# A graph kernel on one core: the sums of twelve of 49 blocks taken from gathered f16 rows instead of count panels

## The chip, the cores and the metric

The kernel runs on one core of one Trainium2 chip. The metric is the device time in microseconds (us) of one execution. Three executions of the kernel before gave 1780.34, 1781.81 and 1783.65 us; the median is 1781.81.

## The reference

There are 6,250 nodes of 128 features and 106,250 edges, sorted by their target `dst` (100,000 random ones and a loop for each node). Three layers of message passing come first, then one attention layer, each with a residual and a layer norm:

```
for l in range(3):
    m = concatenate([x[src], x[dst], edge_attr], axis=1)
    m = einsum('ef,hf->eh', m, Wm[l]) + bm[l]
    x = leaky_relu(segment_sum(m, dst), 0.01)
x = leaky_relu(x, 0.01);   x1 = layernorm(x_in + x)
h = x1 @ W;   e = leaky_relu(a_src[src] + a_dst[dst], 0.2)
alpha = exp(e - e_max[dst]) / denom[dst]
out = layernorm(x1 + segment_sum(alpha * h[src], dst) + bias)
```

A layer's sum over edges of `x[src]` is a product of a matrix of edge counts (source node by target node) with the rows of x. That sum is what the change is about.

## The kernel before

**Blocks and panels.** The nodes are padded to NB = 49 blocks of 128 (P). The counts of all edges into one block of targets are a panel: 128 partitions (the source within its block) by 49 x 128 f16 columns, 1.6 MB. Values are kept as pairs of f16, a high and a low half, so that their products are exact enough. GQ = 4: blocks 3, 7, ..., 47 (twelve, NJ = 12) have a special part in the attention stage already.

**Stage 1, prep (line 283 on).** The edge list is cut to windows, keys are built, the first layer's transformed rows `zs` (high and low half) are made.

**Stage 2, build (line 603 on), which is also layer 0.** For each panel o VectorE makes one-hot matrices in four batches (`one_hots`, lines 664 to 674: one instruction for the columns at L670, 1568 elements per partition, one for the rows at L672, 1024), and between them adds up the edge attributes (`ea_step`, L680 to L690) and finishes the block before the last (`add_up`, L700 to L706). TensorE multiplies the one-hots to counts in eight units of four matmuls (L746), ScalarE casts each unit to the f16 stage (L795), SyncE's queue stores the panel to DRAM (L654), and TensorE, ten units later, multiplies the staged panel with `zs` (49 matmuls of 256 columns, L760) to the block's sum. GpSimd gathers each panel's edge attributes by an indirect DMA (L640; it waits until the panel two before has been added up, L639) and in panels 4 to 15 also the edge ends of one special block (L643, 19 tiles of 128 edges, GT = 19).

**Stages 3 and 4, layers 1 and 2 (line 830 on).** ScalarE and VectorE split the new rows into `x_hi` and `x_lo` (L894, L1009), seven parts each. Then TensorE runs 13 groups: twelve of four panels and one of the last panel (`group`, L1183). A group is seven pieces (PC) of seven source blocks; for each block two matmuls, high and low (L1191, L1193), whose moving operand is 512 columns, a 128-wide slice of four panels. The pieces are read back from DRAM by SyncE's queue (L966); there is one buffer for each of the seven, so a piece of the next group is read as soon as TensorE has used this one. Between the pieces stand the node steps of the group before (`node_step`, L1170): degrees (L1135), the linear layer (L1144 to L1146), transposes (L1152), and in layer 2 two more (L1159, L1166). VectorE's share of them is `node_steps` (L1023), ScalarE's `take` (L903). GpSimd has nothing to do. The loops are hardware loops (Fori).

**Stage 5, attention (line 1517 on).** Its dense part reads three of each four panels. For the special blocks GpSimd gathers the 19 x 128 source rows straight from a table in DRAM by 228 indirect DMAs (L1651, 1036 bytes a row), and TensorE multiplies them with one-hot matrices of the edges (L1877). So the counts of the special blocks are used by layers 1 and 2 alone.

## Time and profile before

| | us |
|---|---|
| median of three executions | 1781.81 |
| the profiled execution's own time | 1780.12 |
| span of its profile, first to last instruction | 1778.4 |
| TensorE busy / VectorE busy / ScalarE busy / GpSimd busy | 1619.3 / 1177.8 / 910.7 / 371.5 |
| TensorE's mean granted clock, as a share of full speed | 0.96 |
| DMA traffic | 393.6 MB, 221 GB/s over the span |

The execution's own time lies 1.7 us above the span and 1.7 us below the median. Busy time of TensorE is modelled from pipelined matmuls, so the distance between the starts of two matmuls tells more than their length. One slice of the profile's strip is 44.5 us; the five stages can be told apart in it by the engine that is at 9 (VectorE in stage 2, TensorE alone in stages 3 and 4, TensorE and VectorE in stage 5).

### The profile page before, as it was taken

To read this page: it belongs to the slowest core of one execution; us is meant where nothing else is said; L and a number is where in the kernel's file an instruction comes from. 1 tells how busy PE (TensorE), PEld (TensorE's weight loads), DVE (VectorE), ACT (ScalarE), POOL (GpSimd) and SP (SyncE) were. 2 spreads that over 40 slices of the span, in tenths; PEclk is the share of its full clock that TensorE was granted. 3 is DMA by queue.
4 is the path that set the end of the run, shared out by engine and by line. 5 is a ranking of instruction groups with operands and counts; after the bars stand their busy time and mean duration, and the time that the engine had idled before them with its cause. 6 is when DMAs were issued, how large, how long until landed. Compare 5 with 4: busy or idle time off the path is not lost. (4 is left out here: it accounts for less than half of the span.)

```text
span 1778.4 us, 31214 instructions
## 1 busy us (share of the span) xinstructions
PE 1619.3 (91%) x11427; PEld 1116.1 (63%) x11427; DVE 1177.8 (66%) x2419; ACT 910.7 (51%) x1787; POOL 371.5 (21%) x334
## 2 busy tenths in 40 slices
PE   5499999999999799999979999998189999999995
PEld 4377777777777344444444444444078888888884
DVE  7899999999998201100022333333689999999996
ACT  3377777777776300000021111111479888888885
POOL 6222201000010000000000000000027666665660
PEclk9689999999999899999989999999589999999998
DMA  3166565656655887888569888982587766766661
GB/s 132 55 222 246 216 246 212 241 223 229 236 219 216 290 274 252 256 272 252 172 230 297 282 272 272 285 270 78 189 245 230 228 206 213 223 215 209 200 200 51
DMA packets 193010, 393.58 MB, mean 221 GB/s; under 512 B 11593, under 2 KB 171927, under 8 KB 186224
## 3 DMA queue, kind: packets, MB, share of 16 engines
q1 hardware_dynamic: 140756, 306.33, 50.7%
q0 software_dynamic: 19424, 66.16, 12.2%
q10 hardware_dynamic: 32700, 19.37, 3.6%
q8 instruction: 80, 1.31, 0.3%
q14 instruction: 50, 0.41, 0.1%
HBM read 296.88 MB, written 94.92 MB: 220 GB/s over the span
## 5 line engine op out<-in xcount | busy, mean ns | idle before, releaser
L1191 PE MATMUL wide<-l_piece,l_x_hi 128*128 128x512 f16 (+1 forms) x1274 | 460.9, 369 | 7.6 <-DMA l_piece<-counts 7.6
L1193 PE MATMUL wide<-l_piece,l_x_lo 128*128 128x512 f16 (+1 forms) x1274 | 460.3, 369 | 0.0
L1651 POOL DMA_INDIRECT acc<-weighted_rows,edge_pairs x196 | 230.6, 1177 | 906.0 <-DMA weighted_rows<-att_wh 768.4
L1856 PE MATMUL bank<-att_wh,shared 128*128 128x258 f16 x2352 | 396.4, 274 | 0.0
L795 ACT CAST count_stage<-wide 128x784 f16<-128x784 f32 x392 | 318.1, 813 | 140.1 <-PE wide L746 138.1
L1856 PE MATMUL wide<-att_wh,shared 128*128 128x258 f16 x1274 | 336.3, 275 | 38.6 <-DVE shared L1730 33.9
L1913 ACT ACTIVATE att_steps<-feat,att_steep_src 128x384 bf16<-128x384 f32 (+1 forms) x637 | 325.8, 589 | 30.6 <-DVE shared L1730 30.1
L760 PE MATMUL bank<-zs,count_stage 128*128 128x256 f16 x2401 | 334.0, 273 | 0.0
L1856 PEld LDWEIGHTS bank<-att_wh,shared 128*128 128x128 f16 x2352 | 230.6, 98 | 31.2
L760 PEld LDWEIGHTS bank<-zs,count_stage 128*128 128x128 f16 x2401 | 230.9, 97 | 26.2
L746 PE MATMUL wide<-shared 128*128 128x196 f16 x1568 | 206.8, 254 | 31.3 <-DVE shared L672 23.4
L1191 PEld LDWEIGHTS wide<-l_piece,l_x_hi 128*128 128x128 f16 x1274 | 125.5, 99 | 149.0 <-issue 21.7
L1193 PEld LDWEIGHTS wide<-l_piece,l_x_lo 128*128 128x128 f16 x1274 | 125.6, 99 | 138.4 <-issue 10.5
L670 DVE TENSOR_TENSOR shared<-edge_keys,iota_pairs 128x1568 f16<-128x1568 f16 x196 | 188.7, 963 | 1.3 <-issue 1.3
L746 PEld LDWEIGHTS wide<-shared 128*128 128x128 f16 x1568 | 133.1, 99 | 84.5 <-DVE shared L672 79.0
L1027 DVE TENSOR_TENSOR l_xd<-feat,wide 128x512 f32<-128x512 f32 (+1 forms) x26 | 17.0, 654 | 221.3 <-PE wide L1135 221.3
L1856 PEld LDWEIGHTS wide<-att_wh,shared 128*128 128x128 f16 x1274 | 123.4, 98 | 62.9 <-issue 30.5
L1730 DVE TENSOR_TENSOR shared<-shared,att_steps 128x1536 f16<-128x1536 f16 (+3 forms) x182 | 148.4, 815 | 12.0 <-PE bank L1856 9.7
L1733 DVE TENSOR_TENSOR shared<-shared 128x1536 f16<-128x1536 f16 (+3 forms) x182 | 149.9, 823 | 6.3
L640 POOL DMA_INDIRECT count_eg<-in_ea,first_edge x49 | 48.8, 995 | 427.6 <-DVE count_eas L690 403.7
L672 DVE TENSOR_TENSOR shared<-edge_keys,iota_pairs 128x1024 f16<-128x1024 f16 x196 | 133.1, 679 | 0.0
L1030 DVE SCALAR_TENSOR_TENSOR l_y<-wide,feat 128x512 f32<-128x512 f32 (+1 forms) x26 | 17.2, 661 | 138.3 <-ACT feat L917 138.3
(250 smaller groups left out, 1507.7 us busy)
## 6 DMA issues: line engine op xcount, KB each, us to landing
l_piece<-counts SPq DMA_DIRECT2D x168, 896.0 KB, 4.9
counts<-count_stage SPq DMA_DIRECT2D x49, 1568.0 KB, 7.0
shared<-counts SPq DMA_DIRECT2D x84, 672.0 KB, 4.4
weighted_rows<-att_wh SPq DMA_DIRECT2D x7, 906.5 KB, 12.0
table_h<-l_hrow ACTq DMA_DIRECT2D x12, 264.0 KB, 3.7
l_piece<-counts SPq DMA_DIRECT2D x14, 224.0 KB, 2.5
acc<-weighted_rows,edge_pairs POOLq DMA_INDIRECT x196, 3.8
shared<-in_x ACTq DMA_DIRECT2D x12, 256.0 KB, 5.9
```

The lines of the kernel that those rows point to most:

```text
L670: nc.vector.tensor_tensor(cols[:, v, :, :, :], key[:, 0, :, :].unsqueeze(2).to_broadcast([P, BG // 2, CW, 2]), iota2[:].unsqueeze(1).to_br ...
L672: nc.vector.tensor_tensor(lows[:, v, :, :, :], key[:, 1, :, :].unsqueeze(2).to_broadcast([P, BG // 2, P, 2]), iota2[:, 0:P, :].unsqueeze(1 ...
L746: mm = nc.tensor.matmul(wide[n % 2][:, g * 256:g * 256 + CW], lows[:, b % NV, m // 2, :, m % 2], cols[:, b % NV, m // 2, :, m % 2], start= ...
L760: mm = nc.tensor.matmul(got[:, 0:2 * D], stage[:, o % NS, b * P:(b + 1) * P], zs[:, b, :, :].rearrange("p k f -> p (k f)"), start=(b == 0) ...
L795: nc.scalar.copy(to[:, u, :, :, :], wide[n % 2][:].rearrange("p (g n) -> p g n", g=UG)[:, :, 0:CW].rearrange("p g (b w) -> p g b w", w=GW) ...
L1191: nc.tensor.matmul(bank[v][:, 0:n * P], x_hi[:, blk_h, :], moving, start=(blk_h == 0), stop=False)
L1193: mm = nc.tensor.matmul(bank[v][:, 0:n * P], x_lo[:, blk_h, :], moving, start=False, stop=(blk_h == NB - 1))
L1651: pool.indirect_dma_start(edge_row(i).bitcast(I32), None, wtab, bass.IndirectOffsetOnAxis(ap=gpairs[:, j, t, 0:1].bitcast(U32), axis=0)).t ...
L1730: nc.vector.tensor_tensor(pos, p_in, steps[:, s % NV, 0:n, 0:hn, :].rearrange("p s b n -> p s (b n)"), ALU.min).then_inc(pos_ready, 1)
L1733: nc.vector.tensor_tensor(masks[:, s % NV, 1, 0:n, 0:hn, :].rearrange("p s b n -> p s (b n)"), p_in, pos, ALU.subtract).then_inc(rest_read ...
L1856: mm = nc.tensor.matmul(bank[2 * (d + 1) + kind][:, 0:2 * HE], masks[:, s % NV, kind, d, h, :], wh[:, b, kind * 2 * HE:(kind + 1) * 2 * HE ...
L1913: st = nc.scalar.activation(steps[:, s % NV, 0:n, h, :], row_q, ACT.Relu, bias=steep_src[:, b:b + 1], scale=STEEP)
```

## The change

Twelve blocks (o = 3, 7, ..., 47; `LG`) get no count panel; the other 37 are `DENSE`. Their sums come from rows: the high and low f16 halves of a layer's rows (512 bytes a node) are stored to a table in DRAM (`ztab`, one for each layer, seven stores of 459 KB on SyncE's queue), GpSimd gathers the source rows of the block's edges from it, 19 indirect DMAs of 128 rows for each block and layer (228 in each of build, layer 1 and layer 2), and TensorE multiplies them with one-hot matrices made by one VectorE instruction for each block (128 x 2560 elements).

In the build the stores of `ztab[0]` stand at the end of SyncE's part of prep. GpSimd's order becomes: attribute gather of panel o+1, then in the first panel of four the edge ends of the next special block, in the second, third and fourth 6, 6 and 7 row gathers. The rows land in 20 places in tiles that are idle there. A special panel has no counting, no cast and no store.

In layers 1 and 2 the groups are cut as in the attention stage: group 0 holds blocks 0 to 2, group q the special block 4q-1 and the dense blocks 4q to 4q+2, group 12 blocks 47 and 48. The dense matmuls have 384 columns instead of 512. The special block's 2 x 19 matmuls (128 columns) stand in five parts after pieces 2 to 6; in group 1 all stand after piece 6. `rows16` is one buffer of 19 tiles: GpSimd overwrites a tile when the four-tile part it is in has been used. SyncE's queue reads group 0's pieces, then stores the table, then reads on. The hardware loops become straight code. `x_hi` and `x_lo` become one tile `x2`. The attention stage only counts its gather semaphores from another start. The core of the diff:

```diff
--- before.py
+++ after.py
@@ -70,11 +70,16 @@
...
+    LG = list(range(NJ))
+    DENSE = [o for o in range(NB) if (o + 1) % GQ or o // GQ not in LG]
+    EP = 4
+    NEP = -(-(GT + 1) // EP)
...
+    ztab = [nc.dram_tensor(f"rows_hi_lo_{l}", [NP, 2 * D], F16).ap() for l in range(3)]
...
+                    for c in range(PC):
+                        sp.wait_ge(z_lo, min(NR, -(-(c + 1) * PH // 2)))
+                        sp.dma_start(ztab[0][c * PH * P:(c + 1) * PH * P, :].rearrange("(k p) f -> p k f", p=P),
+                                     zs[:, c * PH:(c + 1) * PH, :, :].rearrange("p k h f -> p k (h f)")).then_inc(ztab_out, 16)
...
-                        for o in range(NPAN):
+                        def attributes(o):
                             if o >= 2:
                                 pool.wait_ge(eas_ready, o - 1)
                             pool.indirect_dma_start(eg[:, o % 2, :, :].rearrange("p s f -> p (s f)"), None, ea,
                                                     bass.IndirectOffsetOnAxis(ap=first_of[:, o:o + 1], axis=0)).then_inc(eg_got[o % 2], 16)
-                            if 4 <= o < 4 + NJ:
-                                pool.indirect_dma_start(gpairs[:, o - 4, :, :].rearrange("p t k -> p (t k)"), None, pairs,
-                                                        bass.IndirectOffsetOnAxis(ap=gidx[:, o - 4:o - 3], axis=0)).then_inc(pairs_in, 16)
+
+                        def edge_ends(j):
+                            pool.indirect_dma_start(gpairs[:, j, :, :].rearrange("p t k -> p (t k)"), None, pairs,
+                                                    bass.IndirectOffsetOnAxis(ap=gidx[:, j:j + 1], axis=0)).then_inc(pairs_in, 16)
+
+                        def edge_rows(g, tiles):
+                            for t in tiles:
+                                k = g * GT + t - len(homes)
+                                if k >= 0:
+                                    pool.wait_ge(edges_used, k // GT * NEP + k % GT // EP + 1)
+                                pool.indirect_dma_start(edge_row(g, t), None, ztab[0],
+                                                        bass.IndirectOffsetOnAxis(ap=gpairs[:, LG[g], t, 0:1].bitcast(U32), axis=0)
+                                                        ).then_inc(edge_got[t // EP], 16)
+
+                        attributes(0)
+                        edge_ends(0)
+                        for o in range(NPAN):
+                            if o + 1 < NPAN:
+                                attributes(o + 1)
+                            j, i = o // GQ, o % GQ
+                            if i == 0 and j < NJ:
+                                pool.wait_ge(pairs_in, 16 * (j + 1))
+                            if i == 0 and j + 1 < NJ:
+                                edge_ends(j + 1)
+                            if o == 1:
+                                pool.wait_ge(ztab_out, 16 * PC)
+                            if j in LG and i:
+                                edge_rows(LG.index(j), range(6 * i - 6, 6 * i if i < GQ - 1 else GT))
...
-                        for o in range(NPAN):
-                            sp.wait_ge(unit_taken, UN * (o + 1))
-                            sp.dma_start(counts[o], stage[:, o % NS, :]).then_inc(stored[o % NS], 16)
+                        for d, o in enumerate(DENSE):
+                            sp.wait_ge(unit_taken, UN * (d + 1))
+                            sp.dma_start(counts[o], stage[:, d % NS, :]).then_inc(stored[d % NS], 16)
...
-                        def one_hots(b):
-                            o, i, v = b // 4, b % 4, b % NV
+                        def one_hots(o, i):
+                            if o not in DENSE:
+                                if i == 1:
+                                    edge_onehots(o)
+                                return
+                            b = 4 * DENSE.index(o) + i
+                            v = b % NV
...
+                        def edge_onehots(o):
+                            g, j = gathered(o), o // GQ
+                            dve.wait_ge(pairs_in, 16 * (j + 1))
+                            nc.vector.tensor_tensor(gdl[:, j, 0:GT], gpairs[:, j, :, 1], base[:, o:o + 1].to_broadcast([P, GT]),
+                                                    ALU.subtract).then_inc(edge_local, 1)
+                            dve.wait_ge(edge_local, g + 2)
+                            if g:
+                                dve.wait_ge(edges_used, NEP * g)
+                            nc.vector.tensor_tensor(edge_mask, gdl[:, j, :].rearrange("p (t k) -> p t k", k=2).unsqueeze(2)
+                                                    .to_broadcast([P, (GT + 1) // 2, P, 2]),
+                                                    iota16[:].unsqueeze(1).to_broadcast([P, (GT + 1) // 2, P, 2]), ALU.is_equal
+                                                    ).then_inc(edge_hot, 1)
...
+                        def edge_sums(o, part, got):
+                            g = gathered(o)
+                            if part == 0:
+                                pe.wait_ge(edge_hot, g + 1)
+                            if part < NEP:
+                                pe.wait_ge(edge_got[part], 16 * min(EP, GT - part * EP) * (g + 1))
+                                tiles = range(part * EP, min(GT - 1, (part + 1) * EP))
+                            else:
+                                tiles = range(GT - 1, GT) if part == UN - 1 else range(0)
+                            if part == UN - 1:
+                                pe.wait_ge(eaT_ready, o + 1)
+                                nc.tensor.matmul(got[:, 0:D], eaT[:, o * P:(o + 1) * P], w0es[:], start=False, stop=False)
+                            for t in tiles:
+                                mm = nc.tensor.matmul(got[:, 0:2 * D], edge_mask[:, t // 2, :, t % 2], edge_row(g, t),
+                                                      start=(t == 0), stop=(t == GT - 1))
+                            if part < NEP - 1 or part == UN - 1:
+                                mm.then_inc(edges_used, 1)
+                            if part == UN - 1:
+                                pe.wait_ge(edges_used, NEP * (g + 1))
+                                pe.sem_inc(s_sum, 1)
...
+        at = NP + QP * D + (NP + P) // 2
+        rows16 = shared[:, at:at + GT * D].bitcast(F16).rearrange("p (t f) -> p t f", f=2 * D)
+        def of_quad(q):
+
+            a, z = (0 if q else 1), 1 + min(QP - 1, NB - GQ * q)
+            return a, z, slice((GQ * q - 1 + a) * P, (GQ * q - 1 + z) * P), slice(a * P, z * P)
+
+        def edges_of(q):
+            return LG.index(q - 1) if q - 1 in LG else None
+
+        def dense_from(q):
+
+            return 1 if q == 0 or edges_of(q) is not None else 0
...
-                x_hi, x_lo = (c1.enter_context(nc.sbuf_tensor(f"l{l}_{k}", [P, NB, D], F16)) for k in ("x_hi", "x_lo"))
-                xh, xl = (a[:].rearrange("p k f -> p (k f)") for a in (x_hi, x_lo))
+                x2 = c1.enter_context(nc.sbuf_tensor(f"l{l}_x_hi_lo", [P, NB, 2, D], F16))
...
-                        pool.sem_inc(s_tick, 1)
+                        if l == 0:
+                            pool.sem_inc(s_tick, 1)
+                        else:
+                            pool.wait_ge(ztab_out, 16 * PC * (l + 1))
+                            for g, j in enumerate(LG):
+                                n = l * len(LG) + g
+                                for t in range(GT):
+                                    if n:
+                                        pool.wait_ge(edges_used, NEP * (n - 1) + t // EP + 1)
+                                    pool.indirect_dma_start(rows16[:, t, :], None, ztab[l],
+                                                            bass.IndirectOffsetOnAxis(ap=gpairs[:, j, t, 0:1].bitcast(U32), axis=0)
+                                                            ).then_inc(edge_got[t // EP], 16)
...
+                            def take(q):
+
+                                Q = base_q + q
+                                a, z, at, w = of_quad(q)
+                                rows = slice((GQ * q - 1 + a) * P, (GQ * q - 1 + z) * P)
+                                act.wait_ge(used, (Q + 1) * PC)
+                                d = slice(dense_from(q) * P, z * P)
+                                if edges_of(q) is not None:
+                                    act.wait_ge(edges_used, NEP * (edge_count(l, q) + 1))
+                                    v = Q % 2
+                                    nc.scalar.activation(sums[:, v, 0:P], bank[7][:, v * P:(v + 1) * P], ACT.Copy, scale=unit[:, 3:4])
+                                nc.scalar.activation(sums[:, Q % 2, d], bank[Q % 2][:, d], ACT.Copy, scale=unit[:, 3:4]).then_inc(taken, 1)
                                 if last:
-                                    act.wait_ge(last_stored, 32 * (q + 1))
...
+                            read(0)
+                            for c in range(PC):
+                                sp.wait_ge(lo_ready, PC * fl + c + 1)
+                                sp.dma_start(ztab[l][c * PH * P:(c + 1) * PH * P, :].rearrange("(k p) f -> p k f", p=P),
+                                             x2[:, c * PH:(c + 1) * PH, :, :].rearrange("p k h f -> p k (h f)")).then_inc(ztab_out, 16)
+                            for q in range(1, NQA):
+                                read(q)
...
+                            for q in range(NQA + 1):
+                                if q < NQA and edges_of(q) is not None:
+                                    edge_onehots(q)
+                                if q:
+                                    node_steps(q - 1)
...
+                            def edge_sums(q, i):
+                                n, v = edge_count(l, q), (base_q + q) % 2
+                                if i == 0:
+                                    pe.wait_ge(edge_hot, n + 1)
+                                last_t = min(GT, (i + 1) * EP)
+                                pe.wait_ge(edge_got[i], 16 * (last_t - i * EP) * (n + 1))
+                                for t in range(i * EP, last_t):
+                                    for half in range(2):
+                                        mm = nc.tensor.matmul(bank[7][:, v * P:(v + 1) * P], rows16[:, t, half * D:(half + 1) * D],
+                                                              edge_mask[:, t // 2, :, t % 2], start=(t == 0 and half == 0),
+                                                              stop=(t == GT - 1 and half == 1))
+                                mm.then_inc(edges_used, 1)
...
-                                    pe.wait_ge(piece_got[c], 16 * (base_q + q + 1))
+                                    pe.wait_ge(piece_got[c], 16 * (Q + 1))
+                                        b = c * PH + h
+                                        for half in range(2):
+                                            mm = nc.tensor.matmul(bank[v][:, d0 * P:z * P], x2[:, b, half, :], piece[:, c, 0:z - d0, h * P:(h + 1) * P],
+                                                                  start=(b == 0 and half == 0), stop=(b == NB - 1 and half == 1))
                                     mm.then_inc(used, 1)
-                                    if before is not None:
-                                        node_step(c, *before)
-
+                                if q == 1:
+                                    for i in range(NEP):
+                                        edge_sums(q, i)
+
+                            for q in range(NQA):
+                                group(q)
```

In `take` and `linear` the slices follow the new cut (`of_quad`); the arithmetic and its order are as before.

## Rows read from the trace of the kernel before

**Rows 1.** Page, VectorE in 40 slices; stretches: build, layer 1, layer 2, busy us by engine.

```profile
DVE  7899999999998201100022333333689999999996
...
98.00:586.00 488.00, 462.76 (x4109) 376.04 (x4107) 472.30 (x761) 358.93 (x626) 60.37 (x58) 1.00 0.59 225
586.00:904.00 318.00, 310.01 (x1417) 140.10 (x1417) 38.84 (x68) 35.29 (x47) 0.00 (x0) 0.98 0.77 248
904.00:1262.00 358.00, 333.70 (x1564) 160.93 (x1564) 116.95 (x500) 56.42 (x84) 0.00 (x0) 0.95 0.78 247
```

**Rows 2.** VectorE in order of time, build: start us, length us, line.

```profile
547.66 0.96 DVE L670 TENSOR_TENSOR shared<-edge_keys,iota_pairs 128x1568 f16<-128x1568 f16 x1
...
548.54 0.68 DVE L672 TENSOR_TENSOR shared<-edge_keys,iota_pairs 128x1024 f16<-128x1024 f16 x1
...
549.14 0.45 DVE L690 TENSOR_REDUCE count_eas<-count_eg 128x33 f32<-128x165 f32 x1
```

**Rows 3.** GpSimd in order of time, build.

```profile
139.20 0.94 POOL L640 DMA_INDIRECT count_eg<-in_ea,first_edge  x1 [7.38 <-DVE count_eas L690]
140.44 1.39 POOL L643 DMA_INDIRECT edge_pairs<-in_pairs,edge_at  x1 [0.30 <-issue]
149.22 0.94 POOL L640 DMA_INDIRECT count_eg<-in_ea,first_edge  x1 [7.38 <-DVE count_eas L690]
```

**Rows 4.** Line 640 by itself: time from issue to landing.

```profile
DMA to landing us min/median/max: 4.6/5.0/7.0
```

**Rows 5.** Line 1651 by itself, the attention stage's gathers: issue to landing.

```profile
DMA to landing us min/median/max: 2.7/3.7/6.4
```

**Rows 6.** Line groups of the page: the same gathers, a weight load.

```profile
L1651 POOL DMA_INDIRECT acc<-weighted_rows,edge_pairs x196 | 230.6, 1177 | 906.0 <-DMA weighted_rows<-att_wh 768.4
...
L1191 PEld LDWEIGHTS wide<-l_piece,l_x_hi 128*128 128x128 f16 x1274 | 125.5, 99 | 149.0 <-issue 21.7
```

**Rows 7.** GpSimd in order of time, attention: one of a run of gathers.

```profile
1331.50 0.95 POOL L1651 DMA_INDIRECT acc<-weighted_rows,edge_pairs  x1 [0.30 <-issue]
```

**Rows 8.** TensorE in order of time, layer 1: 512 columns, then 128 columns.

```profile
888.21 0.38 PE L1191 MATMUL wide<-l_piece,l_x_hi 128*128 128x512 f16 x1
...
888.42 0.38 PE L1193 MATMUL wide<-l_piece,l_x_lo 128*128 128x512 f16 x1
...
898.76 0.22 PE L1191 MATMUL wide<-l_piece,l_x_hi 128*128 128x128 f16 x1
898.82 0.22 PE L1193 MATMUL wide<-l_piece,l_x_lo 128*128 128x128 f16 x1
```

**Rows 9.** VectorE and ScalarE in order of time, layer 1: first, two groups, last.

```profile
586.34 0.20 DVE L991 TENSOR_REDUCE unit<-row_norms 128x1 f32<-128x49 f32 x1 [5.85 <-PEq L1232]
...
617.97 0.69 DVE L1027 TENSOR_TENSOR l_xd<-feat,wide 128x512 f32<-128x512 f32 x1 [20.06 <-PE wide L1135]
...
642.94 0.69 DVE L1027 TENSOR_TENSOR l_xd<-feat,wide 128x512 f32<-128x512 f32 x1 [16.35 <-PE wide L1135]
...
902.26 0.27 ACT L921 COPY acc<-bank 128x128 f32<-128x128 f32 x1 [0.96 <-PE bank L1152]
```

**Rows 10.** The same, layer 2, with TensorE's linear step of one group.

```profile
905.48 0.17 DVE L993 TENSOR_REDUCE unit<-largest 128x1 f32<-128x13 f32 x1 [3.28 <-PEq L1232]
...
1202.02 0.68 DVE L1027 TENSOR_TENSOR l_xd<-feat,wide 128x512 f32<-128x512 f32 x1
...
1203.76 1.02 PE L1144 MATMUL wide<-l_sums,w 128*128 128x512 f32 x2
...
1228.32 0.68 DVE L1027 TENSOR_TENSOR l_xd<-feat,wide 128x512 f32<-128x512 f32 x1
...
1259.32 0.15 DVE L1087 SCALAR_TENSOR_TENSOR peak<-l_self_e 128x1 f32<-128x1 f32 x1
```

**Rows 11.** DMA: the stretch from 592 to 617 us, and a queue of the page.

```profile
DMA packets 5470, 9.49 MB, mean 379 GB/s; under 512 B 176, under 2 KB 5469, under 8 KB 5469
...
q10 hardware_dynamic: 32700, 19.37, 3.6%
```

343 lines of the change are left out of this document (176 added, 167 removed).

## The prediction

> **What bounds the kernel now.** I read the page first, then busy time by stretch, then the order of time on each engine. In the build VectorE is busy 472.3 of 488 us [rows 1], and the attribute gathers, which follow its pace, start 10.01 us apart (139.20, 149.22) [rows 3]: a panel costs 10.01 us, and VectorE sets it. TensorE is nearly as busy in the records, but 83 matmuls and two transposes fit in one panel with room: the waits on VectorE's one-hots stand before most counting units. In layers 1 and 2 TensorE is busy 310.0 of 318 and 333.7 of 358 us and GpSimd not at all [rows 1]. A group takes 24.97 us in layer 1 and 26.30 us in layer 2, from one L1027 to the next [rows 9, 10]. The attention stage is left as it is; the change only numbers its semaphores anew, for nothing.
>
> **Build.** Start to start, L670 takes 0.88 and L672 0.60 us [rows 2]; four batches are 5.92 us. A special panel drops them, and its 32 counting matmuls, eight casts and its store, which lie beside VectorE. It adds a subtraction and its link (0.3 us, from the small steps around it) and the mask of 2560 elements: from 1568 elements in 0.88 and 1024 in 0.60, 0.51 ns an element, so 1.39 us. The panel becomes 10.01 - 5.92 + 1.69 = 5.78 us, 4.23 less; twelve of them give 50.8 us. The 20 matmuls that replace 82 are off the path.
>
> GpSimd gets 19 gathers for each four panels. The floor of one is 1.25 us from start to start: 0.95 us and 0.30 between two, whatever stands ready [rows 7]. In the attention stage, where VectorE is as full as here, the mean is 1.177 + 0.30 = 1.48 us [rows 6, 7]. Four panels last 3 x 10.01 + 5.78 = 35.8 us. GpSimd needs four attribute gathers (4 x 1.24), the edge ends (1.39 + 0.30) [rows 3] and 19 x 1.48: 34.8 us, or 30.4 at the floor. It fits, barely. What is queued behind the row gathers is the next attribute gather, and VectorE waits for that. The tightest is the one after the seven: it goes out some 11 us after the start of the special panel, lands 5 to 7 us later [rows 4], and is wanted at 5.8 + 10.0 + 1.5 = 17.3 us. I take 3 us in all for late ones: **build -48** (bounds -51 and -15, the latter below). The table store in prep (3.2 MB) and SyncE's wait for it lie beside VectorE's work there: 0, at most 2.
>
> **Layer 1.** TensorE's spacing is 0.215 us at 512 columns and 0.056 at 128 [rows 8]. A group's 98 dense matmuls shrink from 21.1 to 98 x 0.161 = 15.8 us, the 38 edge matmuls add 2.1, the node steps keep 24.97 - 21.1 = 3.9: 21.8 us. But GpSimd needs 19 x 1.25 = 23.8 us a group, at the least, and with single-buffered tiles it has no more than that group's time. So **GpSimd takes over as the bound**: layer time is table time, plus 228 gathers, plus landing, plus tail. VectorE is busy a tenth of the time there, so I take 1.26 us a gather.
>
> Table time: the stage starts at 586.34 [rows 9]. The 4.7 MB of group 0 are queued first; at 379 GB/s [rows 11] they end 14 us after the start (2 us to begin with). The table's 6272 packets of 512 bytes follow in the same queue. The nearest row is the queue that carries x and x1 rows: 3.6% of 16 x 1778 us over 32,700 packets is 31 ns a packet [rows 11], on 16 engines 12 us. With the receipt: 27.5 us. Group 1 is through its dense part well before its rows, so TensorE stands still; GpSimd doesn't. Then 227 x 1.26 = 286.0, landing 3.7 [rows 5], the last three tiles 0.5, and the tail, 3.65 us now from the last matmul (898.82) to the end of L921 [rows 8, 9], with one more ScalarE copy 4.0. Sum 321.7 us. Before: 902.53 - 586.34 = 316.2. **Layer 1 +5.5** (bounds -10, if the table stands 15 us sooner, beside the reads; +50 at attention's pace).
>
> **Layer 2.** Node steps keep 26.30 - 21.1 = 5.2: TensorE 23.1 us a group. A second thing comes in: VectorE makes the next mask (1.4 us) before `node_steps`, right where L1027 starts late already: it ended 1202.70, the linear step began 1203.76 [rows 10]. That step now wants to start 1.5 us sooner (two pieces of 14 matmuls at 0.161) and xd is 1.4 us later, so TensorE waits about 1.9 us: 25.0 us a group, against 19 x 1.28 = 24.3 on GpSimd. Group 1's last edge part is done at 27.5 + 18 x 1.28 + 3.7 + 0.5 = 55 us, ten groups bring 305, the next xd comes 7 us into the last group, and from xd of group 11 to the end it is 31.1 us now [rows 10]: 343 us. Before: 1259.47 - 905.48 = 354.0. **Layer 2 -11** (bounds -20 and +29).
>
> **Sum.** -48 + 5.5 - 11 = -53.5, against the profiled execution's own 1780.1: 1726.6. The median is 1.7 above that execution: 1728 us. DMA is no bound: a group's dense reads fall by a quarter, from 0.77 of the stretch, and the gathers bring 1.2 MB.
>
> **Two rules of the Trainium skill.** The record for short pairs is 0.056 us a matmul [rows 8]. By the Trainium skill, "TensorE: Matmul & The Clock Gate", section "Back-to-back issue gap", a stream of weight loads and matmuls of 128 columns runs at about 81 ns each. By that the 38 edge matmuls would cost 1.0 us more a group, hidden in layer 1, 11 us in layer 2: an estimate of 1739 us from that page. The trace does not agree with it here.
>
> The build's gathers meet long VectorE instructions; the attention stage's take 1177 ns where the floor is 0.95 us, and L643 takes 1.39 in lock step with VectorE [rows 3, 6, 7]. By the Trainium skill, "SBUF — State Buffer", section "Who interferes with whom", two-input VectorE instructions did not stall a GpSimd DMA and copies did. By that build gathers would stay at the floor, and layer 1, whose only such copy is short, too. The first row speaks against it in the build, so I keep 1.48 there.
>
> **The rivals.**
> - *GpSimd bounds the build too.* For: L643's 1.39 us is repeated at every panel, so a gather may meet the same instruction each time. At 1.69 us each, four panels need 38.8 us instead of 35.8: 3 x 12 = 36 us lost, **1764**. Against: attention's mean under the same load. Chance 0.17.
> - *Slower: gathers in layers 1 and 2 cost what they cost in attention.* Their pace g sets both layers: layer 1 is 35.7 + 227g, layer 2 46.7 + 227g (15 us of tail after the last rows). Against 316.2 and 354.0, and with 48 won in the build, it turns at g = 1.40. At 1.48 the sum is -48 + 55 + 29 = +36: **1818**. For: the mean of attention's gathers [rows 6]. Against: they ran beside a VectorE at 8 to 9 tenths [rows 1]; in the layers it is busy 12 and 33% [rows 1], and the mask adds 6. Chance 0.09.
> - *TensorE's weight loads don't hide behind 128 columns.* A load is 99 ns [rows 6] against 56 of spacing: 38 x 0.043 = 1.6 us a group, hidden in layer 1, 18 us in layer 2: **1746**. Against: the last group, where loads alternate in just this way. Chance 0.05.
> - *The table stands early.* If stores and reads share the engines, or the small packets pair up, both layers start their gathers up to 15 us sooner: layer 1 307, and layer 2 333, since TensorE needs some 45 us for its first two groups: **1703**. Chance 0.12.
> - *Nothing comes of it.* If the data sent the kernel down its other way, or the special panels waited a full panel for their rows, build gains go and the time is **1775 to 1785**. Chance 0.04.
>
> **How the numbers follow.** My forecast has 0.53. Its own range is 1716 to 1742 (build 44 to 51, 1.25 to 1.30 us a gather, table time 5 us either way). With the bound build and the slow loads inside, the range is 1708 to 1768; outside stay half of the early table, the slower case and part of the last one. A measurement of this kernel can tell 0.2%, 3.6 us, from no change. Faster by more has 0.86 (the forecast, GpSimd in the build, the loads, the early table, less a little for a miss of several terms), slower 0.11, the same 0.03.
>
> **What would show it.** Right: special panels of 5.8 us on VectorE; GpSimd at 1.25 to 1.3 us a gather with no gap in layer 1 and idle TensorE before the last edge part of each group; groups of 24 and 25 us; the first layer gather 27 us after the stage's first VectorE instruction. Wrong: attribute gathers that VectorE waits for (L680 with idle time before it), gathers of 1.4 us and more where VectorE is quiet, TensorE without a gap in layer 1 (then my floor for a gather doesn't hold), or a build that is no shorter than 455 us.

## The result and the profile after

The median of 20 executions is 1776.34 us (1770.34 to 1783.79), beside 1780.85 us (1779.24 to 1783.65) for the kernel before: ratio 0.9974, 95% interval 0.9964 to 0.9983. The change brings 4.5 us where 53.5 were forecast, and the time lies outside the forecast's range of 1708 to 1768 us. The profiled execution took 1776.74 us, its span is 1774.6 us.

The same three stretches as in [rows 1], for the changed kernel (windows: us, then busy us on TensorE, its weight loads, VectorE, ScalarE, GpSimd, granted clock, DMA share, GB/s):

```profile
98.00:574.00 476.00, 401.70 (x3371) 332.71 (x3368) 421.83 (x691) 280.68 (x530) 354.12 (x282) 0.92 0.62 222
574.00:905.00 331.00, 288.39 (x1873) 170.46 (x1873) 56.86 (x80) 37.05 (x59) 223.84 (x228) 0.93 0.75 235
905.00:1258.00 353.00, 310.65 (x2021) 188.56 (x2021) 132.99 (x511) 44.21 (x86) 229.50 (x228) 0.92 0.80 248
```

In every stretch it is now GpSimd that has new work, and no engine is full: VectorE has 54 idle us in the build, TensorE some 42 in each layer. The stages by VectorE's first instruction in each (the first one-hot, the reduction that opens a layer, the first of the attention stage):

| us | prep | build | layer 1 | layer 2 | attention |
|---|---|---|---|---|---|
| before | 77.1 | 509.2 | 319.1 | 357.3 | 515.6 |
| changed | 77.9 | 496.2 | 330.8 | 353.2 | 516.6 |
| difference | +0.8 | -13.0 | +11.6 | -4.1 | +1.0 |
| forecast | 0 | -48 | +5.5 | -11 | 0 |

**Build.** GpSimd in order of time, end of one special panel's seven row gathers (L678), the attribute gathers (L666) and the edge ends (L670):

```profile
187.81 1.45 POOL L678 DMA_INDIRECT dst<-rows_hi_lo,edge_pairs  x1 [0.30 <-issue]
189.56 2.01 POOL L678 DMA_INDIRECT dst<-rows_hi_lo,edge_pairs  x1 [0.30 <-issue]
191.88 1.32 POOL L666 DMA_INDIRECT count_eg<-in_ea,first_edge  x1 [0.30 <-issue]
...
202.97 1.18 POOL L666 DMA_INDIRECT count_eg<-in_ea,first_edge  x1 [0.30 <-issue]
204.46 1.34 POOL L670 DMA_INDIRECT edge_pairs<-in_pairs,edge_at  x1 [0.30 <-issue]
208.60 0.94 POOL L666 DMA_INDIRECT count_eg<-in_ea,first_edge  x1 [2.81 <-DVE src L761]
```

VectorE there: the first step on the attributes (L751, wants the gather), the mask (L740, the one-hot matrices of a special block's edges), the last step on the attributes (L761, frees the buffer):

```profile
180.78 1.53 DVE L751 TENSOR_TENSOR count_eg<-count_eg,slot_held 128x1320 f32<-128x1320 f32 x1
188.35 0.44 DVE L761 TENSOR_REDUCE src<-count_eg 128x33 f32<-128x165 f32 x1
189.23 1.53 DVE L751 TENSOR_TENSOR count_eg<-count_eg,slot_held 128x1320 f32<-128x1320 f32 x1
190.89 1.49 DVE L740 TENSOR_TENSOR shared<-edge_local,iota_pairs 128x2560 f16<-128x2560 f16 x1
200.28 1.56 DVE L751 TENSOR_TENSOR count_eg<-count_eg,slot_held 128x1320 f32<-128x1320 f32 x1 [3.62 <-DMA count_eg<-in_ea,first_edge]
```

The buffer was free at 188.79, but the attribute gather went out at 191.88, behind the seven. The L751 that wants it could start only 8.40 us after that, and VectorE stood still for 3.62 us. Groups of lines sum it up for the build:

```profile
L678 POOL DMA_INDIRECT src<-rows_hi_lo,edge_pairs x72 | 93.1, 1293 | 21.9 <-issue 21.6 <-PE bank L835 0.3
L751 DVE TENSOR_TENSOR count_eg<-count_eg,slot_held 128x1320 f32<-128x1320 f32 x49 | 75.0, 1531 | 40.0 <-DMA count_eg<-in_ea,first_edge 40.0
L666 POOL DMA_INDIRECT count_eg<-in_ea,first_edge x49 | 62.6, 1277 | 60.6 <-issue 34.9 <-DVE src L761 25.7
```

VectorE waits 40.0 us for attribute gathers. A row gather takes 1.27 us on the mean (228 of them, 288.7 us over the four groups of places), an attribute gather 1.28, each with 0.30 behind it; the attribute gathers of two periods of four panels start at 152.63 and 191.88: 39.25 us. Nothing else is left in such a period: in the later ones GpSimd's 24 gathers are busy for 30.1 to 30.8 us, 24 distances of 0.30 us make 7.3, and one wait for an attribute buffer brings 1.3 us more (2.5 in two earlier periods).

**Layer 1.** TensorE, end of a group: the matmuls of the rows (L1332) wait for the gathers.

```profile
701.28 0.52 PE L1332 MATMUL bank<-shared 128*128 128x128 f16 x6 [2.72 <-DMA shared<-rows_hi_lo,edge_pairs]
725.52 0.52 PE L1332 MATMUL bank<-shared 128*128 128x128 f16 x6 [2.12 <-DMA shared<-rows_hi_lo,edge_pairs]
749.96 0.52 PE L1332 MATMUL bank<-shared 128*128 128x128 f16 x6 [2.13 <-DMA shared<-rows_hi_lo,edge_pairs]
```

GpSimd's first and last row gather of the layer, and one of the few that are long:

```profile
599.77 0.94 POOL L997 DMA_INDIRECT shared<-rows_hi_lo,edge_pairs  x1 [45.19 <-DMA rows_hi_lo<-l_x_hi_lo]
...
628.47 2.22 POOL L997 DMA_INDIRECT shared<-rows_hi_lo,edge_pairs  x1 [0.30 <-PE bank L1332]
...
891.86 0.94 POOL L997 DMA_INDIRECT shared<-rows_hi_lo,edge_pairs  x1 [0.30 <-PE bank L1332]
```

227 spacings in 292.1 us: 1.287 us each, 24.45 a group, without a gap on GpSimd.

**Layer 2.** From the third group to the eleventh TensorE waits 1.30 us in each for xd, the first of VectorE's node steps, which stands behind the mask; windows around one such wait (columns as above, the granted clock third from the end):

```profile
1065.60:1067.00 1.40, 0.10 (x2) 0.10 (x1) 1.23 (x2) 0.00 (x0) 1.40 (x1) 1.00 1.02 385
1067.00:1069.00 2.00, 2.00 (x4) 0.50 (x4) 0.00 (x0) 0.00 (x0) 1.39 (x3) 0.96 1.10 364
1069.00:1071.00 2.00, 2.00 (x3) 0.65 (x3) 0.00 (x0) 0.00 (x0) 1.48 (x2) 0.50 0.95 280
1071.00:1073.00 2.00, 2.00 (x10) 1.07 (x9) 1.09 (x2) 0.58 (x1) 1.60 (x2) 0.69 0.62 177
1073.00:1076.00 3.00, 3.00 (x26) 1.97 (x25) 0.30 (x1) 0.00 (x0) 2.17 (x3) 1.00 0.32 49
```

The two us from 1069 on are granted 0.50 of full speed, the lower of the clock's levels (1.2 GHz), and a part of the next two. Groups take 24.88 us, and 26.5 to 26.7 in the four whose mean granted clock is 0.94 and not 1.00. Three of the four have the wait for xd ahead of the fall; in the first group it was a wait of 2.65 us for rows. Six other groups have the same wait for xd and keep the full clock.

### The profile page after: what moved, and what is told of

It is laid out like the page before. It is cut to its first block and busy times, and to the rows that moved or that the text cites. A ratio compares the mean times of both kernels' runs of the same rounds, so it can differ in the third digit from the quotient of the medians.

```text
span 1774.6 us, 30603 instructions
## 1 busy us (share of the span) xinstructions
PE 1509.6 (85%) x11595; PEld 1128.1 (64%) x11595; DVE 1160.0 (65%) x2371; ACT 821.0 (46%) x1704; POOL 1125.6 (63%) x1018
## 3 DMA queue, kind: packets, MB, share of 16 engines
q8 instruction: 96, 1.57, 0.4%
## 5 line engine op out<-in xcount | busy, mean ns | idle before, releaser
L997 POOL DMA_INDIRECT shared<-rows_hi_lo,edge_pairs x456 | 453.3, 994 | 221.8 <-issue 130.4
L1348 PE MATMUL wide<-l_piece,l_x_hi_lo 128*128 128x384 f16 (+1 forms) x2548 | 439.8, 329 | 14.1 <-DMA l_piece<-counts 8.0
L1348 PEld LDWEIGHTS wide<-l_piece,l_x_hi_lo 128*128 128x128 f16 x2548 | 245.8, 101 | 179.8 <-issue 49.2
L2070 ACT ACTIVATE att_steps<-feat,att_steep_src 128x384 bf16<-128x384 f32 (+1 forms) x637 | 325.6, 590 | 30.7 <-DVE shared L1887 30.1
L893 ACT CAST count_stage<-wide 128x784 f16<-128x784 f32 x296 | 238.7, 812 | 172.9 <-PE wide L818 169.1
L857 PE MATMUL bank<-zs,count_stage 128*128 128x256 f16 x1813 | 246.8, 279 | 0.3 <-PE bank L835 0.3
L818 PE MATMUL wide<-shared 128*128 128x196 f16 x1184 | 167.5, 270 | 79.9 <-DVE shared L728 76.9
L857 PEld LDWEIGHTS bank<-zs,count_stage 128*128 128x128 f16 x1813 | 178.2, 99 | 24.2 <-issue 0.5
L726 DVE TENSOR_TENSOR shared<-edge_keys,iota_pairs 128x1568 f16<-128x1568 f16 x148 | 143.0, 966 | 0.0
L678 POOL DMA_INDIRECT src<-rows_hi_lo,edge_pairs x72 | 93.1, 1293 | 21.9 <-issue 21.6
L751 DVE TENSOR_TENSOR count_eg<-count_eg,slot_held 128x1320 f32<-128x1320 f32 x49 | 75.0, 1531 | 40.0 <-DMA count_eg<-in_ea,first_edge 40.0
L666 POOL DMA_INDIRECT count_eg<-in_ea,first_edge x49 | 62.6, 1277 | 60.6 <-issue 34.9
```

The lines of the kernel that those rows point to most:

```text
L726: nc.vector.tensor_tensor(cols[:, v, :, :, :], key[:, 0, :, :].unsqueeze(2).to_broadcast([P, BG // 2, CW, 2]), iota2[:].unsqueeze(1).to_br ...
L818: mm = nc.tensor.matmul(wide[n % 2][:, g * 256:g * 256 + CW], lows[:, b % NV, m // 2, :, m % 2], cols[:, b % NV, m // 2, :, m % 2], start= ...
L857: mm = nc.tensor.matmul(got[:, 0:2 * D], stage[:, d % NS, b * P:(b + 1) * P], zs[:, b, :, :].rearrange("p k f -> p (k f)"), start=(b == 0) ...
L893: nc.scalar.copy(to[:, u, :, :, :], wide[u % 2][:].rearrange("p (g n) -> p g n", g=UG)[:, :, 0:CW].rearrange("p g (b w) -> p g b w", w=GW) ...
L997: pool.indirect_dma_start(rows16[:, t, :], None, ztab[l], bass.IndirectOffsetOnAxis(ap=gpairs[:, j, t, 0:1].bitcast(U32), axis=0)).then_in ...
L1348: mm = nc.tensor.matmul(bank[v][:, d0 * P:z * P], x2[:, b, half, :], piece[:, c, 0:z - d0, h * P:(h + 1) * P], start=(b == 0 and half == 0 ...
```

## The experiments

Ratios are to the kernel before, timed beside each in five rounds. The times of stages are from the one execution of each run that was profiled, which need not be the median one.

**1. Fourteen of nineteen rows in the build.**

```diff
+                    t += t % EP == 0
                     return homes[(g * GT + t) % len(homes)]
...
                             for t in tiles:
+                                if t % EP == 0:
+                                    continue
                                 k = g * GT + t - len(homes)
...
```

> The changed kernel, but in the build only 14 of the 19 row gathers of a block go out (the first tile of each four is left out, its product uses the rows of the next tile, so the first layer's sums of the twelve blocks are not the reference's). Theory: GpSimd bounds the build of the changed kernel. Its period of four panels is 39.25 us there, and 24 gathers and the edge ends at 1.57 us from start to start are 38 of it. With 19 + 1 of them (31 us) VectorE's own 35.8 us becomes the bound again: the build is 12 x 3.4 = 41 us shorter, the time 1735 us (1730 to 1745), and VectorE does not wait for an attribute gather. Rival: a special panel is slow by itself, because VectorE there waits for TensorE's sums or for an attribute gather that lands late whatever is queued ahead of it: the build stays within 10 us of the changed kernel's, the time is 1766 to 1777 us.

1739.85 us, ratio 0.9764 (0.9750 to 0.9778). The build is 462.5 us, 33.7 less than in the changed kernel, and the other stages are as they were (layer 2 2.7 less). The attribute group:

```profile
L754 DVE TENSOR_TENSOR count_eg<-count_eg,slot_held 128x1320 f32<-128x1320 f32 x49 | 74.7, 1524 | 5.9 <-DMA count_eg<-in_ea,first_edge 5.9
```

Four panels now take 35.9 us (10.02, 8.52, 7.34 and 10.02 from one L754 to the next, from 203.14 on), and VectorE's waits are 5.9 us instead of 40.0, all of them in the first five panels. The rival falls: a special panel costs VectorE what was forecast, and GpSimd's queue was the bound.

**2. The layers' part alone.**

```diff
-    DENSE = [o for o in range(NB) if (o + 1) % GQ or o // GQ not in LG]
+    DENSE = list(range(NB))
...
-                            if j in LG and i:
+                            if False:
```

> One part of the change alone: the build counts all 49 panels as before and gathers no rows; layers 1 and 2 gather the rows of the twelve blocks as in the changed kernel. Theory: the stages add up. From start to start the changed kernel has 13.1 us less than before in the build, 11.6 more in layer 1 and 4.1 less in layer 2. Without the first the time is 1776.3 + 13.1 = 1789.5 us (1787 to 1792), 0.4 to 0.6% slower than before, with 10.01 us a panel in the build. Rival: part of layer 1's loss comes out of the build (the order of what is in the queues, the clock with which the stage starts): then layer 1 comes back to some 320 us and the time is 1778 to 1783.

1787.79 us (1782.56 to 1789.62), ratio 1.0038 (1.0024 to 1.0052). Build 509.3, as before; layer 1 328.1 and layer 2 350.5 in the fastest of the five executions, 5 us below the median. The stages add up, to within 2.7 us in each layer: without the gain in the build the change makes the kernel 0.4% slower.

**3. Fourteen of nineteen rows in the layers.**

```diff
                                 for t in range(GT):
+                                    if t % EP == 0:
+                                        continue
                                     if n:
...
```

> The changed kernel, but in layers 1 and 2 only 14 of the 19 row gathers of a block go out (the first tile of each four is left out, its products use the next tile's rows, so the sums of the twelve blocks are not the reference's there). Theory: in layer 1 GpSimd's pace bounds the changed kernel (24.45 us a group); with 14 gathers (18 us) TensorE goes at 22.0 us, so layer 1 is 12 x 2.2 and some of the first group's wait, 25 us shorter. In layer 2 TensorE's wait for xd behind the mask bounds it (24.9 us a group, some 26.5), which stays: 0 to 5 us. Time 1748 us (1745 to 1752). Rival: the rows' landing or TensorE's own stalls set layer 1: it stays within 8 us, the time is 1768 or more. Or both layers gain the same 25 us, if GpSimd bounds layer 2 too: 1727.

1735.05 us (1727.90 to 1736.71), ratio 0.9741 (0.9723 to 0.9759). Layer 1 is 289.5 us, 41.2 less, more than expected: its groups now take 22.0 us, which makes 21 us in the ten between the first and the last; the rest is at the ends. From one xd to the next the first group takes 21.2 us instead of 26.9 and the last, with one dense block, 10.8 instead of 24.1: GpSimd needs its 24 us there too. Layer 2 is 347.5, 5.7 less. (The profiled execution took 1728.18 us, so some 7 us of these gains are not in the median.) So GpSimd bounds layer 1. In layer 2 the groups stay at 24.9 and, in two cases, 26.5 us, with the wait for xd: TensorE sets them. But in the changed kernel GpSimd has hardly a gap there either: its 227 spacings are 1.314 us, 25.0 us a group. Two bounds lie within 0.1 us of each other.

**4. The mask behind xd.**

```diff
                                 nc.vector.tensor_tensor(xd[:, w], feat[:, at], bank[2][:, w], ALU.mult).then_inc(xd_ready, 1)
+                                if then is not None:
+                                    edge_onehots(then)
...
```

> The changed kernel, but in layers 1 and 2 VectorE makes the next block's mask after the first of the node steps (xd), not before it. Theory: in layer 2 TensorE waits 1.30 us for xd in each group and in four groups of twelve its clock falls after that wait (groups of 26.5 us instead of 24.88). With the mask behind xd the wait goes; TensorE alone needs 23.6 us, GpSimd 19 x 1.25 + 0.5 = 24.3, so groups are 24.3 us, none is 26.5, layer 2 is 12 to 14 us shorter and the time 1763 us (1760 to 1767). Rival: the mask, now later, holds up the rest of the node steps or the first edge part, or the bound is GpSimd's pace already: the time is 1772 to 1778.

1772.20 us, ratio 0.9949 (0.9936 to 0.9963): 4 us, not 13. Layer 2 is 345.5 us, 7.7 less. TensorE's wait for xd is gone and with it the falls of the clock (0.99 and more granted in every group of layer 2 but the last). But TensorE now waits for rows:

```profile
1009.34 0.63 PE L1335 MATMUL bank<-shared 128*128 128x128 f16 x8 [0.33 <-DMA shared<-rows_hi_lo,edge_pairs]
1013.98 0.52 PE L1335 MATMUL bank<-shared 128*128 128x128 f16 x6 [1.29 <-DMA shared<-rows_hi_lo,edge_pairs]
```

The expectation missed how near GpSimd's pace lies (0.99 + 0.30 us a gather, 24.5 a group). The build of this profile is 502.0 us with the instructions of the changed kernel's 496.2. One gather makes most of the difference:

```profile
91.00 7.62 POOL L666 DMA_INDIRECT count_eg<-in_ea,first_edge  x1 [5.80 <-DVE src L761]
```

In the changed kernel's profile the same gather took 1.43 us. The build is 4 us behind after six panels, and stays so almost to its end. The profiles of runs 1, 7 and 8 have one such gather of 7.6 us too, those of runs 2, 3, 5, 6, 9 and 10 none. Why it lasts so long is open.

**5. Which VectorE instruction holds up a gather.** Eight instructions of one kind after the node steps, each group another kind; beside them, GpSimd:

```diff
...
+                                        if q % 3 == 0:
+                                            at_idle = nc.vector.tensor_tensor(idle16[:], six[0], six[1], ALU.is_equal)
+                                        elif q % 3 == 1:
+                                            at_idle = nc.vector.tensor_reduce(idle16[:, 0:12], x2[:, 0:6, :, :].rearrange("p k h f -> p (k h) f"), AX.X, ALU.max)
+                                        else:
+                                            at_idle = nc.vector.tensor_copy(idle16[:], six[0])
...
```

> The changed kernel with extra VectorE work in layer 1, where VectorE is idle: after each group's node steps eight instructions on 1536 f16 elements: in one group of three with two inputs in SBUF (tensor_tensor), in the next a reduction (one input), in the third a copy (one input, f16). Theory: a gather that finds a VectorE instruction with two SBUF inputs running when it starts waits for its end and then takes 0.82 us; so beside the two-input ones gathers take up to 1.8 us, beside reductions 0.94 as ever. Rival: any long VectorE instruction holds a gather up: all three kinds lengthen them. Copies are open: by the Trainium skill (SBUF, State Buffer, section Who interferes with whom) they do stall a GpSimd DMA, two-input ones do not stall its descriptors. The time itself says little; some 1780 us.

One execution took 1785.78 us, layer 1 of it 341.5. VectorE in that layer, a run of eight copies, one of eight with two inputs, one of eight reductions:

```profile
639.68 4.83 DVE L1238 COPY l_idle<-l_x_hi_lo 128x1536 f16<-128x1536 f16 x8
...
662.42 7.90 DVE L1234 TENSOR_TENSOR l_idle<-l_x_hi_lo 128x1536 f16<-128x1536 f16 x8
...
688.26 14.26 DVE L1236 TENSOR_REDUCE l_idle<-l_x_hi_lo 128x12 f16<-128x1536 f16 x8
```

GpSimd beside the copies, the two-input ones and the reductions:

```profile
640.65 0.99 POOL L999 DMA_INDIRECT shared<-rows_hi_lo,edge_pairs  x1 [0.30 <-issue]
641.94 0.94 POOL L999 DMA_INDIRECT shared<-rows_hi_lo,edge_pairs  x1 [0.30 <-issue]
...
665.49 1.68 POOL L999 DMA_INDIRECT shared<-rows_hi_lo,edge_pairs  x1 [0.30 <-issue]
667.47 1.68 POOL L999 DMA_INDIRECT shared<-rows_hi_lo,edge_pairs  x1 [0.31 <-issue]
...
689.42 0.94 POOL L999 DMA_INDIRECT shared<-rows_hi_lo,edge_pairs  x1 [0.30 <-issue]
```

Beside instructions with two inputs in SBUF the gathers take 1.60 to 1.69 us (16 of them), beside the long reductions 0.94 to 0.95 (33), whatever is left of the reduction. The copies look harmless and are not: most gathers beside them fall into step with them and start when 0.08 us of a copy is left. Where more is left, the gather is longer. Two such cases, the first copy of another run of eight (a single one takes 0.54 us) and a copy of the node steps:

```profile
864.75 4.83 DVE L1238 COPY l_idle<-l_x_hi_lo 128x1536 f16<-128x1536 f16 x8
865.02 1.09 POOL L999 DMA_INDIRECT shared<-rows_hi_lo,edge_pairs  x1 [0.30 <-issue]
...
611.47 0.36 DVE L1175 COPY feat<-l_y 128x384 f32<-128x384 f32 x1
611.57 1.07 POOL L999 DMA_INDIRECT shared<-rows_hi_lo,edge_pairs  x1 [0.30 <-issue]
```

The first gather starts with 0.27 us of the copy left, the second with 0.26, and they last 0.82 and 0.81 us beyond its end. The profiles of runs 4, 6, 7, 8 and 10 have 33 more gathers that meet a copy of the node steps with 0.14 to 0.17 us left; all of them last 0.81 to 0.82 us beyond its end. With 0.08 us left the same rule gives 0.90, less than the 0.94 that a gather takes anyway, so it can't be seen. So the rule is wider than the theory had it: a gather that starts while a copy or an instruction with two inputs in SBUF is running waits for its end and then takes 0.82 us, and never less than 0.94 in all; a reduction does not hold it up. One gather of this layer does not fit: at 639.22, beside a short reduction, with the first copy of a run 0.46 us away, it took 1.12 us. The rule fits the changed kernel's own rows: the gather at 189.56 lasts 2.01 us, L751 ends 1.20 us after its start, and 2.01 - 1.20 = 0.81; the one that starts together with L751 at 200.28 takes 0.94. It holds through the whole of that build: of its 289 gathers 201 start beside a two-input instruction that has more than 0.13 us left, and all 201 end 0.81 to 0.83 us after it.

**6. Nine blocks**, without blocks 3, 19 and 35, the mask behind xd.

```diff
-    LG = list(range(NJ))
+    LG = [j for j in range(NJ) if j % 4]
...
```

> Nine blocks gathered instead of twelve: blocks 3, 19 and 35 are counted again (the first, the fifth and the ninth of the twelve), and the mask stands behind xd as in the run before. Theory: in the layers GpSimd's 24.3 us a group bound the changed kernel where TensorE needs 22.1 (layer 1) and 23.6 (layer 2); with a dense group before each three GpSimd catches up, and groups go at TensorE's pace: layer 1 is 9 x 22.1 + 3 x 25.0 = 274 us from the first xd to the last instead of 290, layer 2 9 x 23.6 + 3 x 26.3 = 291 instead of 300. The build loses 3 x 0.8 = 2.4 us. Together 1776.3 - 16 - 9 + 2.4 = 1754 us (1748 to 1760). Rival: GpSimd does not catch up, since the tiles are single-buffered: groups stay at 24.3 us, the dense ones cost 25 to 26.3, and the time is that of the run with the mask alone or above it (1764 to 1775).

1739.78 us, ratio 0.9777 (0.9763 to 0.9790), 8 us better than the expected range. Build 497.0, layer 1 308.6 (22.2 less), layer 2 335.7 (17.5 less). Groups at TensorE's pace, 22.0 and 23.5 us, as forecast here; the surplus is at the ends of layer 1 (first group 23.4 instead of 26.9, last 17.0 instead of 24.1), which the expectation left out.

**7. Gathers spread, twelve blocks.**

```diff
-                NV = 4
+                NV = 3
...
+                        for g in reversed(range(len(LG))):
+                            o = min(o, GQ * LG[g] + GQ - 1)
+                            for t in reversed(range(GT)):
+                                o -= len(plan[o]) >= (5 if LG[g] else 7)
+                                freed = g * GT + t - len(homes)
...
+                                plan[o].insert(0, (g, t))
...
-                            if j in LG and i:
-                                edge_rows(LG.index(j), range(6 * i - 6, 6 * i if i < GQ - 1 else GT))
+                            for g, t in plan[o]:
...
+                                edge_rows(g, [t])
```

> Twelve blocks as in the changed kernel, the mask behind xd; in the build the row gathers go out 5, 5, 5, 4 in the four panels of a group instead of none, 6, 6, 7, with 30 places for rows instead of 20 (three buffers of one-hot batches instead of four pay for them). Theory: two things keep the changed kernel's period at 39.25 us: GpSimd's own time (24 gathers and the ends at 1.57 us, 38 us at most) and its 2.8 us of waiting for an attribute buffer in the panel without row gathers, while VectorE then waits for the attribute gather that left behind the seven. Spread, GpSimd has no such wait: the period is 37.5 to 38, the build 15 to 20 us shorter than in mask_after_xd, the time 1753 to 1758 us. Rival: GpSimd's own time isn't what counts but the place of the attribute gather behind the seven: then the period falls to VectorE's 35.8, and the time is 1732 to 1738. Second rival: three batch buffers hold VectorE up: no gain, 1770 or more.

1768.53 us, ratio 0.9932 (0.9913 to 0.9950): outside the expected range, about the mask's 1772 again. VectorE still waits:

```profile
L761 DVE TENSOR_TENSOR count_eg<-count_eg,slot_held 128x1320 f32<-128x1320 f32 x49 | 75.1, 1532 | 41.6 <-DMA count_eg<-in_ea,first_edge 41.6
L666 POOL DMA_INDIRECT count_eg<-in_ea,first_edge x49 | 76.8, 1567 | 47.5 <-issue 37.0 <-DVE src L771 10.5
```

From 92 to 524 us GpSimd's queue has no wait left: its 24 gathers of a period stand 0.30 us apart, are busy for 30.0 to 32.0 us, and with 7.3 us of distances a period is 37.4 to 39.3 us. Of the 10.5 us that GpSimd waits for L771, 5.8 stand ahead of one attribute gather of 7.62 us at 91.89, and the first eight panels take some 7 us more than eight later ones. That one gather also lifts the mean of the attribute gathers: without it they take 1.44 us, not 1.57; a row gather takes 1.24. So GpSimd's own time bounds the build with twelve blocks; the order of its queue is not what costs.

**8. Nine blocks, spread**: the plan of run 7 with at most 4 row gathers a panel, begun in the dense group ahead, with the edit of run 6.

```diff
-                                o -= len(plan[o]) >= (5 if LG[g] else 7)
+                                o -= len(plan[o]) >= (4 if LG[g] else 7)
```

> nine_blocks with the row gathers of the build spread evenly, at most 4 a panel and already in the group before a block that is gathered again (30 places for rows, three buffers of one-hot batches). Theory: with 5 gathers a panel at 1.57 us (7.9 us) GpSimd no longer bounds anything, VectorE never waits, the build is 49 x 10.01 - 9 x 4.23 = 452 us and its ends, some 470 by the stage's bounds, 27 us less than in nine_blocks: 1713 us (1708 to 1720). Rival: VectorE is held up by the third batch buffer or by gathers that stretch: the build is 480 or more and the time 1725 or more.

1710.85 us (1710.01 to 1714.07), ratio 0.9613 (0.9601 to 0.9626), as expected. Build 470.5 us; VectorE waits 2.4 us for attributes in all:

```profile
L761 DVE TENSOR_TENSOR count_eg<-count_eg,slot_held 128x1320 f32<-128x1320 f32 x49 | 74.7, 1524 | 2.4 <-DMA count_eg<-in_ea,first_edge 2.4
```

With three batch buffers VectorE has no other wait of note before the build's last 15 us, so the second rival of run 7 falls as well. This version beats both kernels.

**9. The same with the mask ahead of xd** (without the edit of run 4):

```diff
-                                if then is not None:
-                                    edge_onehots(then)
```

> nine_spread with the mask ahead of xd again, as in the changed kernel. Theory: where GpSimd is not the bound, the whole of TensorE's wait for xd shows in layer 2: special groups of 24.9 us and more instead of 23.5, 9 x 1.4 = 13 us, and 1.6 us more wherever the clock falls after the wait: 1726 us (1722 to 1731), all of it in layer 2. Rival: the move is worth what it was with twelve blocks, 7.7 us in layer 2 and 4 in the whole: 1715 to 1719.

1728.67 us (1726.60 to 1735.12), ratio 0.9707 (0.9693 to 0.9720). Moving the mask is worth 17.8 us here, against 4 with twelve blocks. Most is in layer 2: special groups of 24.9 us and more instead of 23.5. The profiled execution is the slowest of the five, 1735.12 us; in it layer 2 is 358.1 us instead of 337.3, with one group of 29.7, and layer 1 309.5 instead of 306.7.

**10. The same as 8 with eight blocks:**

```diff
-    LG = [j for j in range(NJ) if j % 4]
+    LG = [j for j in range(NJ) if j % 3]
```

> nine_spread with eight blocks instead of nine (a dense group ahead of each two). Theory: in nine_spread no stage waits for GpSimd any more, so a block that is counted again only costs: 4.2 us in the build, 3 in layer 1 (25.0 instead of 22.0), 2.8 in layer 2 (26.3 instead of 23.5): 1721 us (1718 to 1724). Rival: runs of three blocks still lose some time to late rows at their ends, and runs of two don't: 1708 to 1715.

1721.68 us, ratio 0.9677 (0.9664 to 0.9691): a block counted again costs 10.8 us where 10.0 were expected, so nine is better than eight once GpSimd keeps up.

## Why the prediction was wrong

**The build, 35 of the 49 us that are missing.** The step that failed is GpSimd's sum for four panels, "34.8 us, or 30.4 at the floor. It fits, barely". It took 1.48 us a row gather and 1.24 an attribute gather. Measured are 1.57 and 1.58: 19 x 1.57 + 4 x 1.58 + 1.53 = 37.7 us, more than VectorE's 35.8 before any wait. The attribute gather had 1.24 before because it almost always started in the same quiet place of VectorE's order [rows 3]: 45 of 49 start within 0.05 us of the start of one short instruction (L706) and take 0.94 us. With row gathers ahead of it, it starts anywhere. The mean of the attention stage [rows 6] was no measure either: what counts is which instruction is running when a gather starts (run 5), and the build's are long and have two inputs. On top came GpSimd's own wait for a buffer, 1.3 to 2.5 us in nearly every period. This is what the prediction had named as a sign of being wrong: attribute gathers that VectorE waits for, and a build of more than 455 us (496.2). Run 1 shows that the queue is the bound, runs 7 and 8 that spreading helps only once there is less to gather. The rival "GpSimd bounds the build too" had the mechanism, and its chance of 0.17 was too small, since 1.0 us in 35.8 was taken for room. It gave -12 for this stage, measured is -13.0; that this is so near is in part luck, for its 1.69 us a row gather was too much and its 1.24 for the attributes too little, and it had no wait of GpSimd. The price of a special panel on VectorE was right: the starts of L751 around it lie 8.45 and 11.05 us apart, 3.62 of it the wait, so 4.1 us less than two panels; 4.23 were forecast.

**Layer 1, +11.6 instead of +5.5.** The mechanism was right: no gap on GpSimd, TensorE idle ahead of the last part, and TensorE's own group 22.0 us (run 3) beside 21.8 forecast. Sizes: the table stood after 25.7 us, not 27.5 (-1.8); the spacing is 1.287, not 1.26 (+6.1), since one gather in each group meets the mask and takes up to 2.22 us; from the last gather's start to the next stage it is 13.0 us instead of 11.2 (+1.8).

**Layer 2, -4.1 instead of -11.** 25.0 us a group was right (24.88), with a wait for xd of 1.3 us, not 1.9. Missing was the clock: it fell in four groups, at 1.6 to 1.8 us each, which is nearly all of the 6.9 us that are missing. GpSimd's share was too small as well, 24.3 us a group where 25.0 were measured; it costs nothing beside the 24.88, but it is why moving the mask brought so little in run 4.

**Short pairs, and what holds up a gather.** Short pairs still run at 0.057 us here (eight matmuls of L1332 start at 640.08, the next line at 640.54). By the Trainium skill, "TensorE: Matmul & The Clock Gate", section "Back-to-back issue gap", it would be 81 ns; the trace does not agree.

Run 5 and the build show that copies and two-input instructions hold a gather up and reductions don't. By the Trainium skill, "SBUF — State Buffer", section "Who interferes with whom", a probe saw copies stall a GpSimd DMA, and two-input instructions and reductions not. For copies (1.09 us against 0.94) and for reductions (0.94 to 0.95) run 5 agrees with that. For two-input instructions it does not (1.68 us), and the measurement decides. The same section says that a VectorE instruction with two SBUF inputs contends with a GpSimd instruction that reads SBUF; a gather's indices lie in SBUF, and with that run 5 agrees. That the read of the indices is what waits is inferred.

**The other rivals.** Layer gathers at attention's pace: no, 0.98 + 0.30 us. Slow weight loads: no, 0.057 us a matmul. Table early: by 1.8 us, of 15. Open is why one attribute gather takes 7.6 us in some executions, and why the clock falls in some groups and not in others with the same wait.

## What to carry to other kernels

Add up a queue that works in order with the price that each entry has in its new surroundings, the old entries too, and treat a margin of a few per cent as a bound, not as a fit. An experiment on interference has to vary the moment at which the two meet: in run 5 gathers and copies fell into step, and the mean alone would have called the copies harmless. Moving work to an idle engine pays until that engine is the bound: here nine blocks, gathered in even portions and with the mask moved, bring 70 us, twelve with the same two edits 12. Spare units of work (the dense groups between) let a queue catch up, and only then do the small waits elsewhere, such as a mask ahead of a critical product, show their full price (18 us against some 4).

## What the runs showed of the hardware

- A gather of 128 rows takes 0.94 us and 0.30 to the next. If a VectorE instruction with two SBUF inputs is running as it starts, it takes the rest of that instruction and 0.82 us, 0.94 at the least (201 of 201 in the build). Copies from SBUF to SBUF do the same (1.09 us with 0.27 left, 1.07 with 0.26 left); reductions of 1536 f16 elements did not lengthen it. If the two start together, it takes 0.94.
- A wait of 1.30 us on TensorE can cost as much again: in three of nine groups the clock fell after it (granted 0.50, two us after its end), and the group was 1.6 us longer.
- In four of the eleven profiles of changed kernels one early attribute gather took 7.6 us; in the changed kernel itself it took 1.4.
